# Third expert layer in 39 tiles of 256 list places instead of 23 of 512

## The edit

A tile holds 256 list places, so 39 tiles (9984 places) suffice where 23 of 512 (11776 places) did. A chunk of TensorE, ScalarE and VectorE still fills a bank of 512 columns, but with two of the six chunks of the inner width side by side for the 256 places; so a tile has three such pairs, and there are 117 in place of 138. Matmuls have 256 columns in place of 512, and there are 12 of them in a pair. Downs follow two pairs behind instead of four chunks. Rows are gathered ten tiles ahead (the same 20 blocks of 128). Each tile loads its whole expert, as before.

```diff
-TILE = 512
+TILE = 256
 TILES = (PICKS * NODES + 8 * (TILE - 1)) // TILE
 SUBS = TILES * TILE // P
-LAG = 4
-TURN_AT, COPY_AT, KEEP_AT, OUT_AT, ROWS_AT = 3, 4, 4, 5, 1
+PAIRS = 3
+LAG = 2
+TURN_AT, COPY_AT, KEEP_AT, OUT_AT, ROWS_AT = 0, 1, 2, 0, 1
-ROW_SLOTS, ROWS_AHEAD = 8, 5
+ROW_SLOTS, ROWS_AHEAD = 16, 10
...
             def experts3():
-                FC = L3F[2]
+                FC = PAIRS
                 N = TILES * FC
...
                     for q in range(2):
-                        for part in range(2):
-                            at = part * UPS + q * UPW + f * KH
-                            ins = t.matmul(ps[2 * q + n % 2][:, :], expert3[:, i % 3, at:at + P], tileT[:, i % 2],
-                                           start=(part == 0), stop=(part == 1))
+                        for h in range(2):
+                            for part in range(2):
+                                at = part * UPS + q * UPW + (2 * f + h) * KH
+                                ins = t.matmul(ps[2 * q + n % 2][:, h * TILE:(h + 1) * TILE], expert3[:, i % 3, at:at + P],
+                                               tileT[:, i % 2], start=(part == 0), stop=(part == 1))
                     ins.then_inc(chunk_up, 1)
...
-                    at = 2 * UPS + f * P
-                    for part in range(2):
-                        ins = t.matmul(ps[4 + i % 2][:, :], expert3[:, i % 3, at:at + P], hidp[:, n % (2 * FC), part],
-                                       start=(f == 0 and part == 0), stop=(f == FC - 1 and part == 1))
+                    for h in range(2):
+                        at = 2 * UPS + (2 * f + h) * P
+                        for part in range(2):
+                            ins = t.matmul(ps[4 + i % 2][:, 0:TILE], expert3[:, i % 3, at:at + P],
+                                           hidp[:, n % (2 * FC), part, h * TILE:(h + 1) * TILE],
+                                           start=(f == 0 and h == 0 and part == 0), stop=(f == FC - 1 and h == 1 and part == 1))
...
                 turn_in(0)
-                for n in range(N + FC):
+                for n in range(N + FC + 1):
                     if n < N:
                         project_up(n)
                     if LAG <= n < N + LAG:
@@ ...
                     if f == TURN_AT and i + 1 < TILES:
                         turn_in(i + 1)
-                    if f == OUT_AT and i:
-                        turn_out(i - 1)
+                    if f == OUT_AT and 2 <= i < TILES + 2:
+                        turn_out(i - 2)
```

More of the change, by code:

```diff
@@ L273, in build_program @@
         expert3 = in_arena(3 * ROW3 // 2).bitcast(F16).rearrange("p (s n) -> p s n", s=3)
-        rows3 = in_arena(ROW_SLOTS * 4 * C).bitcast(F16).rearrange("p (s j c) -> p s j c", s=ROW_SLOTS, j=4)
+        rows3 = in_arena(ROW_SLOTS * 2 * C).bitcast(F16).rearrange("p (s j c) -> p s j c", s=ROW_SLOTS, j=2)
         tileT = in_arena(TILE).bitcast(F16).rearrange("p (s n) -> p s n", s=2)
         kept3 = in_arena(2 * TILE).rearrange("p (s n) -> p s n", s=2)
-        outrows = in_arena(3 * 4 * C).rearrange("p (s j c) -> p s j c", s=3, j=4)
+        outrows = in_arena(3 * 2 * C).rearrange("p (s j c) -> p s j c", s=3, j=2)
         xnorm = ACC[:].rearrange("p t c -> p (t c)").bitcast(F16).rearrange("p (t k c) -> p t k c", t=NT, k=2)
@@ L293, in build_program @@
         expert_sum = yTf[0:1, 1376 + TILES * 7:1376 + TILES * 8]
-        sub_t = yTf[:, 1600:1600 + SUBS]
-        sub_none = yTf[:, 1700:1700 + SUBS]
-        sub_no = yTf[:, 1800:1800 + SUBS]
+        sub_t = yTf[:, 1700:1700 + SUBS]
+        sub_none = yTf[:, 1800:1800 + SUBS]
+        sub_no = yTf[:, 1900:1900 + SUBS]
         low_hot = [z[:].rearrange("p t c -> p (t c)").bitcast(BF16).rearrange("p (n q) -> p n q", q=P) for z in (Y, XC)]
@@ L909, in list_picks @@
                 st(v.tensor_scalar(tiles_no, n_of, float(TILE - 1), None, ALU.add))
-                st(v.tensor_scalar(tiles_no, tiles_no, 9, None, ALU.logical_shift_right))
+                st(v.tensor_scalar(tiles_no, tiles_no, 8, None, ALU.logical_shift_right))
                 st(v.tensor_copy(tiles_of, tiles_no))
@@ L917, in list_picks @@
                 st(v.tensor_tensor(passed, bc(first_tile[0:1, 1:8].unsqueeze(1), [1, TILES, 7]),
-                                   bc(iotaW[0:1, 0:TILES].unsqueeze(2), [1, TILES, 7]), ALU.is_le))
+                                   bc(iotaP[0:1, 0:TILES].unsqueeze(2), [1, TILES, 7]), ALU.is_le))
                 st(v.tensor_reduce(expert_sum, passed, AX.X, ALU.add))
@@ L979, in cut_rows @@
                         for h in range(2):
-                            v.wait_ge(rows_sent[h], 32 * (i - 2))
-                    v.tensor_scalar(outrows[:, i % 3].rearrange("p j c -> p (j c)"), ps[7][:, 0:GT * C],
+                            v.wait_ge(rows_sent[h], 16 * (i - 2))
+                    v.tensor_scalar(outrows[:, i % 3].rearrange("p j c -> p (j c)"), ps[7][:, 0:TILE // P * C],
                                     DN_UNSCALE, None, ALU.mult).then_inc(rows_cut, 1)
@@ L1489, in keep @@
                         s.wait_ge(tile_rows, i - 1)
-                    s.activation(kept3[:, i % 2], ps[4 + i % 2][:, :], ACT.Copy).then_inc(tile_kept, 1)
+                    s.activation(kept3[:, i % 2], ps[4 + i % 2][:, 0:TILE], ACT.Copy).then_inc(tile_kept, 1)
                 copy_turned(0)
@@ L1681, in experts3 @@
             def experts3():
-                FC, KH = L3F[2], L3F[1]
+                FC, KH = PAIRS, L3F[1]
                 N = TILES * FC
@@ L1711, in turn_in @@
                 def turn_in(i):
-                    t.wait_ge(rows_in[i % ROW_SLOTS], 64 * (i // ROW_SLOTS + 1))
+                    t.wait_ge(rows_in[i % ROW_SLOTS], 32 * (i // ROW_SLOTS + 1))
                     if i:
```

## What the kernel has to compute

```python
B, T, C, E, H = (8, 512, 64, 8, 682)     # L3_ffn
TOP_K = 2
'router_w': (E, C)   'w1': (E, H, C)   'w2': (E, C, H)   'w3': (E, H, C)
# for each token x and each of its two experts e, with gate g:
#   out += g * ( silu(x @ w1[e].T) * (x @ w3[e].T) ) @ w2[e].T
```

## The kernel as it stood

| what | value |
|---|---|
| time, median of 3 runs | 1337.97 us (1336.36 to 1339.39) |
| the profiled execution | 1338.14 us, its span 1336.1 us |
| mean granted TensorE clock over the span | 0.758 |
| TensorE matmul busy | 896.3 us (67%) |
| VectorE busy | 949.9 us (71%) |
| ScalarE busy | 505.4 us (38%) |
| GpSimd busy | 373.6 us (28%) |
| loads of an expert in the layer | 23 of 890 KB, 4.7 us each to landing |
| chain that ended last, by engine | DVE 35%, PE 30%, issue 11%, POOL 10%, DMA 7%, ACT 6% |

### Its profile

The page is one execution under the profiler, slowest core; times in us unless marked ns, Lnnn a source line. Parts: engine busy times, 40 slices in busy tenths (PEclk is TensorE's granted clock), DMA queues, the critical chain, the costliest instruction groups (busy, mean ns, idle before and its releaser), DMA issues.

```text
span 1336.1 us, 15759 instructions
## 1 busy us (share of the span) xinstructions
PE 896.3 (67%) x5008; PEld 615.1 (46%) x5008; DVE 949.9 (71%) x2135; ACT 505.4 (38%) x912; POOL 373.6 (28%) x399
## 2 busy tenths in 40 slices
PE   2439999991527214999999984884141599988870
PEld 1336777771411113778877753663031244444430
DVE  4887888888586995665656556447789688877754
ACT  3433444441224125242333403332030288776650
POOL 3000000002000104777665200000000367777761
PEclk9655999995557656888888875555555599999995
DMA  8400000000000000111011012452002033333314
GB/s 213 106 1 1 1 1 1 1 1 0 0 0 1 0 0 21 11 10 10 9 8 7 5 26 72 122 162 81 0 32 83 12 104 126 116 105 109 107 48 162
DMA packets 41567, 62.75 MB, mean 47 GB/s; under 512 B 26577, under 2 KB 30545, under 8 KB 40977
## 3 DMA queue, kind: packets, MB, share of 16 engines
q1 hardware_dynamic: 30480, 53.77, 13.3%
q0 software_dynamic: 11008, 8.02, 3.5%
HBM read 44.63 MB, written 17.12 MB: 46 GB/s over the span
## 4 chain that ended last, share of the span: by engine, by line
DVE 35%; PE 30%; issue 11%; POOL 10%; DMA 7%; ACT 6%; DVEq 1%; PEldq 0%; SPq 0%; ACTq 0%; POOLq 0%; PEld 0%
PE ps L1971 7%; PE ps L1764 6%; DMA pick_out<-arena,pick_to 5%; POOL pick_out L2144 5%; DVE X L882 4%; POOL arena L2135 4%; PE ps L1960 4%; DVE seg L740 3%; ACT XC L1583 3%; DVE farsorted L738 2%; PE ps L1950 2%; PE ps L1754 2%; PE ps L1937 2%; DVE ACC L1381 2%; DVE lnvar L635 1%
## 5 line engine op out<-in xcount | busy, mean ns | idle before, releaser
L1764 PEld LDWEIGHTS ps<-dn,hS 128*128 128x128 f32 x1280 | 187.6, 227 | 35.5 <-issue 17.5
L1764 PE MATMUL ps<-dn,hS 128*128 128x64 f32 x1280 | 190.8, 310 | 7.3 <-DVE X L882 5.3
L2135 POOL DMA_INDIRECT arena<-token_rows,pick_from x92 | 92.4, 1004 | 334.1 <-DVE pick_from L952 306.4
L2109 POOL DMA_INDIRECT hS<-src_rows,sil x160 | 161.4, 1009 | 73.3 <-issue 46.9
L1455 ACT ACTIVATE hS<-ps,ub 128x512 f32<-128x512 f32 x160 | 103.4, 684 | 167.5 <-PE ps L1754 167.4
L1695 PE MATMUL ps<-arena 128*128 128x512 f16 x552 | 143.7, 384 | 0.8 <-ACT arena L1484 0.7
L968 DVE SCALAR_TENSOR_TENSOR keys<-ps,sil 128x512 f32<-128x512 f32 x138 | 95.0, 688 | 58.3 <-ACT sil L1472 57.1
L882 DVE SCALAR_TENSOR_TENSOR X<-ps,gate,X 128x64 f32<-128x64 f32 x384 | 82.5, 277 | 62.1 <-PE ps L1764 53.0
L1583 ACT ACTIVATE XC<-iotaP,sil 128x128 f32<-128x128 f32 x160 | 49.0, 389 | 158.3 <-PE ps L1971 158.2
L2144 POOL DMA_INDIRECT pick_out<-arena,pick_to x92 | 97.0, 1054 | 39.3 <-issue 26.1
L1472 ACT ACTIVATE sil<-ps 128x512 f32<-128x512 f32 x138 | 82.6, 599 | 58.9 <-PE ps L1695 58.8
(11 more groups left out here) (398 smaller groups left out, 1516.1 us busy)
## 6 DMA issues: line engine op xcount, KB each, us to landing
arena<-expert_rows SPq DMA_DIRECT2D x23, 890.0 KB, 4.7
expert_rows<-arena SPq DMA_DIRECT2D x8, 890.0 KB, 4.6
arena<-in_up SPq DMA_DIRECT2D x16, 349.0 KB, 6.0
pick_out<-zerob SPq DMA_DIRECT2D x2, 2048.0 KB, 13.8
hS<-src_rows,sil POOLq DMA_INDIRECT x160, 2.4
arena<-in_dn SPq DMA_DIRECT2D x8, 192.0 KB, 5.8
arena<-token_rows,pick_from POOLq DMA_INDIRECT x92, 2.5
pick_out<-arena,pick_to POOLq DMA_INDIRECT x92
```

The source lines that it names most:

```text
L1764: ins = t.matmul(ps[4 + e % 2][:, j * C:(j + 1) * C], hS[0:KH, (e % 2) * FC + f, j * P:(j + 1) * P], dn[m][:, e * FC + f, :], start=(f == ...
L2109: q.indirect_dma_start(gsrc[:, k % GATHERS, c], None, src_rows, bass.IndirectOffsetOnAxis(ap=nodes[:, at:at + 1].bitcast(U32), axis=0)).th ...
L2135: q.indirect_dma_start(rows3[:, i % ROW_SLOTS, j], None, token_rows, bass.IndirectOffsetOnAxis(ap=pick_from[:, n:n + 1].bitcast(U32), axis ...
```

## On the chip

Change in run time: -2.3%.

The changed kernel takes 1305.48 us (1300.18 to 1310.82, 10 runs) against 1336.92 us of the kernel before in the same runs: a ratio of 0.9771, 95% interval 0.9746 to 0.9795, 31 us less. The profiled execution took 1307.95 us, with a span of 1306.1 us.

The account below looks back on a forecast made before the run. GpSimd's transfers bound the third expert layer before, TensorE's wait for DVE's low part after. From 1338 us: 18 less for the tiles, 4 more for loads, 3 less for the shorter list, giving 1321 us, range 1300 to 1343.

Parts of the forecast that it names:

- The new limit: Third expert layer: downs two chunks behind make TensorE wait for DVE's low part; two periods 3.6 us and one 1.8.
- an estimated 0.3 of fill: TensorE in the third expert layer: fill added to 1.3 us for down(n) and up(n+3) after the low part.
- The tile: Third expert layer after the change: about 5.8 us per tile, 226 us for 39, about 18 us less than 245.
- the half of 0.55 us per tile that was put in for turning out: Third expert layer: turning rows out costs 0.55 us per tile of 256, half of it in TensorE's waiting chain.
- the little more for turning in: Third expert layer: turning rows in adds a little to each tile's time; no size given.
- the forecast gain: Whole kernel: 1338 us falls to 1321 us; faster was given 0.79.
- The loads: Third expert layer: 39 whole-expert loads instead of 23 delay GpSimd's scatters, charged at 4 us.
- The start: Ahead of the third expert layer: the shorter list saves about 3 us, an estimate.
- The yardstick for the layer before: Third expert layer before the change: two queues side by side for about 245 us, from which the saving was taken.
- The slower outcome: Third expert layer: lower TensorE clock, or loads and scatters obstructing each other; 6.8 us per tile, kernel about 1357 us; chance 0.15.

## Looking back

### Why the prediction was right, and where its sum was off

**The cause.** In the kernel before, GpSimd set the length of the third expert layer: 184 gathers and scatters at 1.40 us each are 258 us, as long as from its first gather to the landing of its last scatter. TensorE stood close behind: with 28 transfers left out, the chain ran through it at 9.56 us per tile, 220 us for 23 tiles. Both fall with the padded list, which is 15% shorter with tiles of 256. From the first up to the landing of the last scatter the layer took 250.1 us before and 225.2 after, 24.9 us less. With 28 transfers left out of the kernel before, as many as the shorter list saves, the layer was 19.0 us shorter; with only 434 of 512 columns computed, the same share of the work, 3.6 us; and with both 23.2 us. So most of the gain is GpSimd's 28 transfers that are no longer made, up to where TensorE takes over; the columns alone bring little, and the shorter list as a whole brings all but 1.7 us. In the whole time these three kernels took 1319.2 and 1330.4 us against 1334.6, and 1308.3 against 1338.6. Another 5.5 us come ahead of the layer: lists that are made sooner, 2.5 us, and two gathers ahead of the first tile instead of four, 3.0 us.

**The new limit was named rightly.** The forecast said that the shorter lag of the downs makes TensorE wait: the product of pair n+1 runs ahead of the low part of n on VectorE, so two pairs cost one round of up, silu, product, low part and down. The trace shows this round at 3.50 us, forecast 3.6: from the silu to the down 2.00 us, as forecast, and down and up 1.50 us, where 1.3 and an estimated 0.3 of fill were put in. With downs three pairs behind instead of two (at half the expert load in both), the wait of the downs' weight loads for the low part fell from 50.1 to 1.5 us and the layer from 225.1 to 218.2 us. With 28 transfers left out of the changed kernel the layer moved by 1.2 us only: GpSimd no longer sets it.

**The tile was sized too long.** The forecast had 5.8 us per tile and 226 us for 39; the trace shows 5.52 us and 215 us from the first up to the last. The round was 0.1 us shorter, with 1.5 rounds to a tile. And the matmuls that turn rows in and out lie in only one of three rounds of the waiting chain, 0.55 us for two tiles: the half of 0.55 us per tile that was put in for turning out covers both, and the little more for turning in does not show. That is 11 of the 14 us by which the forecast gain (17 us) fell short of the measured one (31 us).

**The loads cost nothing.** The forecast charged 4 us for scatters that are delayed by 39 loads of a whole expert. The delays are there: GpSimd waited 12.1 us for landings in 200 us, and 0.9 us with half the load. But the layer took 225.2 and 225.1 us. A wait on an engine that is ahead is not paid, and the forecast had itself put GpSimd behind TensorE's cycle.

**What was missing from the sum.** The start was put at 3 us for the shorter list, which gave 2.5; that the first tile waits for two gathers instead of four was left out and gave 3.0 us more. The yardstick for the layer before, 245 us, was the window in which rows were read; from the first up to the last landing it was 250.1 us, of which 19 us lay behind the last up, where GpSimd worked off its backlog. In the changed kernel 10 us lie there, which the 39 tiles do not contain. (245 less 226 is also 19 us, where 18 were put in.) The first two add about 8 us to the gain and the third takes 10 from it; that they nearly cancel is luck, and it leaves mainly the tile and the loads as the error of 14 us.

**The slower outcome did not come.** The forecast feared that TensorE's added waits lower its granted clock. They did not: the clock stayed at 1.00 of full speed, the higher level of 2.4 GHz, from 1060 to 1270 us, although the downs waited 38 times from 1060 to 1260 us, up to 1.1 us at a time. The fear had a ground: in the kernel before with only 434 columns computed, TensorE waited 4.4 us for rows until 1206.8 us, and the clock was 0.50, the lower level of 1.2 GHz, from 1206 to 1210 us. Loads did hold up scatters, but not the layer, as the half loads show.

### What to carry to other kernels

Where two engines pace a loop within some 15% of each other, a cut on one alone is worth at most the distance to the other (28 transfers at 1.40 us promised 39 us, and leaving them out shortened the layer by 19.0); look for a change that takes from both, as less padding does (the columns added 4 us to that), and test each half by leaving work out. Compare the halves over the stage itself: its start moved by 8 us from kernel to kernel, and whole times alone made the two halves look worth more together than they were. Before shortening the distance between producer and consumer in a software pipeline, follow the loop once around all engines, with the order in which each engine takes its steps, and divide by the number of items in flight: that gave 3.6 us for two pairs here where 3.50 was measured. Charge a contended transfer only if the engine that waits for it sets the pace.

### What the runs showed of the hardware

Matmuls of half the width cost about half: 8 of 256 columns took 0.89 us in the chain after, 0.111 us each, as against 0.86 us for 4 of 512 in the chain before, 0.215 us each (both at a granted clock of 1.00):

```profile
1067.66 0.86 PE ps L1695 x4
```

Twice as many weights are loaded for the same columns, 0.101 us a load, but they stay hidden behind the matmuls at 256. The Trainium skill's page "TensorE: Matmul & The Clock Gate" (section "Back-to-back issue gap") gives 262 and 518 cycles for an isolated matmul of these widths, which at 2.4 GHz is an estimate of 109 and 216 ns; the trace agrees, and it shows them in a stream with weight loads, for which the same section has about 131 ns at 512 columns.

A GpSimd transfer shows as a bar of about 1.0 us, but the scatter has landed only later. The last one of both kernels took 2.17 us from issue; two others behind the last load of the kernel before took 2.67 and 3.69 us; and those that the chains of both kernels waited for beside expert loads took 3.75 to 5.74 us. The Trainium skill's page "Perfetto Trace Analysis" (section "DMA Instruction — SWDGE (GPSIMD)") says that the profiler's end of such an instruction is the end of descriptor generation and not of the data's movement. The trace agrees that the bar ends ahead of the landing, and the wait of the scatter after next shows the difference; what the bar itself covers no run here shows.
